# Turning and summing a split matrix on TensorE instead of GpSimd, with the attention rounds written out

### What does this kernel compute?

```python
def _L0_gnn_ref(x, adj, ...):                 # x [32, 256, 128], adj [256, 256]
    h = relu(einsum('ts,bsh->bth', adj, x @ Wg0 + bg0))
    h = relu(einsum('ts,bsh->bth', adj, h @ Wg1 + bg1))
    for p in range(1, 5):                     # LSTMs over windows of p tokens
        nw = Tv // p
        wins = h[:, :nw * p, :].reshape(Bv * nw, p, Hd)
        last = _lstm_last(Wih[p - 1], Whh[p - 1], bih[p - 1], bhh[p - 1], wins)
        h = h.at[:, arange(nw) * p + (p - 1), :].set(last.reshape(Bv, nw, Hd))
    return h

def _L1_gnn_ref(h, W, adj):                   # 4 heads of 32
    q, k, v = split(h @ W)
    scores = einsum('bhid,bhjd->bhij', q, k) / sqrt(32) + where(adj == 0, -inf, 0)
    return einsum('bhij,bhjd->bhid', softmax(scores), v)

x = layernorm(x + _L0_gnn_ref(x, adj, ...))
x = layernorm(x + _L1_gnn_ref(x, W, adj))
```

### What does the change do?

GpSimd no longer adds the parts, and `hsum` is gone. TensorE takes each part of a 128-token chunk as the stationary operand against a rounded identity `ident_r`, and sums the two products in PSUM: four products for each element in place of two transposes. `y_in` and its transfers are gone; TensorE reads the normalised element from `res`. All 36 rounds are written out, and waits on constants take the place of waits on registers.

```diff
+        ident_r = sb("ident_r", [P, P], F32R)
-        hsum = adjT
-        y_in = adj_nat[:].rearrange("p s (c d) -> p s c d", d=D)
...
+        def turn_sum(pe, out, n):
+
+            for c in range(C):
+                for k, h in enumerate((h_hi, h_lo)):
+                    part = h[:].rearrange("q (t b) -> q b t", b=B)[:, n, c * P:(c + 1) * P]
+                    last = pe.matmul(out[:, c * P:(c + 1) * P], part, ident_r[:], start=(k == 0), stop=(k == 1))
+            last.then_inc(s_hT, 1)
...
-                for n in range(3):
-                    sp.wait_ge(y_normed, n + 1)
-                    sp.dma_start(y_in[:, n % 2], tokens_of(n)).then_inc(y_staged[n % 2], 16)
...
-                    if position in (0, 2):
-                        sum_parts(position)
-                        sum_parts(position + 1)
...
-                    if position == 4:
-                        sum_parts(4)
...
+                dve.wait_ge(ident_made, 2)
+                dve.tensor_copy(ident_r[:], ident[:]).then_inc(ident_r_made, 1)
...
                     if position in (2, 4, 6):
                         first = position - 2
                         for n in range(first, min(first + 2, LEAD)):
-                            pe.wait_ge(s_hsum, n + 1)
                             wait(pe, s_y, first)
                             o = T if n == LEAD - 1 else (n - first) * T
-                            for c in range(C):
-                                last = pe.transpose(bank[:, SPARE, o + c * P:o + (c + 1) * P],
-                                                    hsum[:, n % 2, c * P:(c + 1) * P], ident[:])
-                            last.then_inc(s_hT, 1)
+                            turn_sum(pe, bank[:, SPARE, o:o + T], n)
...
-            LOOP_FROM, LOOP_TO = OUT_LAG + 3, B - LEAD
...
-                for r in range(LOOP_FROM):
+                for r in range(B + OUT_LAG):
                     batch_round(r, r % 2)
-                with eng.Fori(0, (LOOP_TO - LOOP_FROM) // 2) as it:
-                    batch_round(it * 2 + LOOP_FROM, 1)
-                    batch_round(it * 2 + LOOP_FROM + 1, 0)
-                for r in range(LOOP_TO, B + OUT_LAG):
-                    batch_round(r, r % 2)
...
-                    if here(r + LEAD - 2):
-                        n = r + LEAD - 2
-                        sp.wait_ge(y_normed, n + 1)
-                        sp.dma_start(y_in[:, 1 - slot], tokens_of(n)).then_inc(y_staged[1 - slot], 16)
...
-                    if here(r + LEAD):
-                        n = r + LEAD
-                        wait_apart(pool, (s_hT, n - 1))
-                        h_b, l_b = parts_of(n)
-                        pool.tensor_tensor(hsum[:, nxt].unsqueeze(1), h_b, l_b, ALU.add).then_inc(s_hsum, 1)
...
-                        pe.wait_ge(y_staged[nxt], 8 * (r + 1) + (8 if nxt else 16))
+                        pe.wait_ge(y_normed, r + 2)
...
-                            last = pe.transpose(bank[:, PSUM_QKV, c * P:(c + 1) * P], y_in[:, nxt, c, :], ident[:])
+                            last = pe.transpose(bank[:, PSUM_QKV, c * P:(c + 1) * P], res[:, (r + 1) * C + c, :], ident[:])
...
-                        pe.wait_ge(s_hsum, n + 1)
                         wait(pe, s_y, n)
-                        for c in range(C):
-                            last = pe.transpose(bank[:, PSUM_O, c * P:(c + 1) * P],
-                                                hsum[:, nxt, c * P:(c + 1) * P], ident[:])
-                        last.then_inc(s_hT, 1)
+                        turn_sum(pe, bank[:, PSUM_O, 0:T], n)
```

More of the change, by code:

```diff
@@ L101, in graph_kernel @@
         rstd = sb("rstd", [P, 2 * C], F32)
-        y_in = adj_nat[:].rearrange("p s (c d) -> p s c d", d=D)
         yT = [bg0_adj]
         qk = [graph_rows[:].rearrange("p k d -> p (k d)")]
-        s_hsum = sem("s_hsum")
+        ident_r_made = sem("ident_r_made")
         s_hT = sem("s_hT")
@@ L119, in graph_kernel @@
         wq_scaled = sem("wq_scaled")
-        y_staged = [sem(f"y_staged{s}") for s in range(2)]
         LEAD = 5
@@ L128, in chunk_of @@
             return res[:, bass.ds(n * C + c, 1), :]
-        def parts_of(n):
-            return [h[:].rearrange("q (t b) -> q b t", b=B)[:, bass.ds(n, 1), :].bitcast(F32) for h in (h_hi, h_lo)]
+        def turn_sum(pe, out, n):
[4 more added lines that the diff above has]
+            last.then_inc(s_hT, 1)
         with ExitStack() as st:
@@ L386, in low_part @@
                     pool.tensor_tensor(dst, full, hi.bitcast(F32), ALU.subtract).then_inc(lo_done[slot], 1)
-                def sum_parts(n):
-                    h_b, l_b = parts_of(n)
[L391 to L394, removed]
                 def normalise(n):
@@ L409, in normalise @@
                     pool.wait_ge(rstd_made, n + 1)
-                    wait(pool, s_yT, n - 1)
                     pool.tensor_tensor(tokens_of(n), y_centred[:], scale, ALU.mult).then_inc(y_normed, 1)
                 def early(position):
-                    if position in (0, 2):
-                        sum_parts(position)
-                        sum_parts(position + 1)
                     if position in (3, 4):
                         normalise(position - 3)
-                    if position == 4:
-                        sum_parts(4)
                     if position == 7:
@@ L840, in early @@
                 def early(position):
+                    if position == 2:
+                        for s in range(2):
+                            pe.wait_ge(hi_done[s], steps_before(SKIPS, 1, 0))
+                            pe.wait_ge(lo_done[s], steps_before(SKIPS, 1, 0))
+                        pe.wait_ge(ident_r_made, 1)
                     if position == 6:
-                        pe.wait_ge(y_staged[0], 16)
+                        pe.wait_ge(y_normed, 1)
                         pe.wait_ge(s_y, LEAD - 1)
                         for c in range(C):
-                            last = pe.transpose(bank[:, SPARE, c * P:(c + 1) * P], y_in[:, 0, c, :], ident[:])
+                            last = pe.transpose(bank[:, SPARE, c * P:(c + 1) * P], res[:, c, :], ident[:])
                         last.then_inc(s_yT, 1)
@@ L932, in here, with waits @@
                 return not isinstance(n, int) or 0 <= n < B
-            def wait_apart(eng, *pairs):
-                eng.wait_ge(ident_made, 2)
+            def waits(eng, *pairs):
                 for semaphore, value in pairs:
@@ L982, in batch_round @@
                         width = cols.stop - cols.start
-                        wait_apart(pool, (moments_made, k), (rstd_made, k - 1))
+                        waits(pool, (moments_made, k), (rstd_made, k - 1))
                         pool.tensor_tensor(var_eps[:, cols], moments[:, nxt, cols, 1],
                                            eps_col[:].broadcast_to([P, width]), ALU.add).then_inc(var_eps_made, 1)
-                        wait_apart(pool, (var_eps_made, k), (y_normed, r + LEAD - 2 if here(r - 1 + LEAD - 2) else 0),
+                        waits(pool, (var_eps_made, k), (y_normed, r + LEAD - 2 if here(r - 1 + LEAD - 2) else 0),
                                    (out_normed, r - OUT_LAG if here(r - 1 - OUT_LAG) else 0))
@@ L993, in batch_round @@
                         scale = rstd[:, 0:C].unsqueeze(2).broadcast_to([P, C, D])
-                        wait_apart(pool, (y_normed, n), (s_yT, n - 1))
+                        waits(pool, (y_normed, n))
                         pool.tensor_tensor(y_centred[:], tokens_of(n), mean, ALU.subtract).then_inc(y_centred_made, 1)
-                        wait_apart(pool, (y_centred_made, n + 1), (rstd_made, k))
+                        waits(pool, (y_centred_made, n + 1), (rstd_made, k))
                         pool.tensor_tensor(tokens_of(n), y_centred[:], scale, ALU.mult).then_inc(y_normed, 1)
@@ L1002, in batch_round @@
                         scale = rstd[:, C:2 * C].unsqueeze(2).broadcast_to([P, C, D])
-                        wait_apart(pool, (out_normed, n))
+                        waits(pool, (out_normed, n))
                         pool.tensor_tensor(centred[:], tokens_of(n), mean, ALU.subtract).then_inc(out_centred, 1)
-                        wait_apart(pool, (out_centred, n + 1), (rstd_made, k),
+                        waits(pool, (out_centred, n + 1), (rstd_made, k),
                                    (out_written[slot], 8 * n - (8 if slot else 0) if here(n - 2) else 0))
@@ L1009, in batch_round @@
                         n = r - 2
-                        wait_apart(pool, (attn_made, n + 1))
+                        waits(pool, (attn_made, n + 1))
                         pool.tensor_tensor(tokens_of(n), tokens_of(n), attn[:, slot], ALU.add).then_inc(sum_made, 1)
@@ L1119, in batch_round @@
                         n = r - SUM_LAG
-                        wait_apart(dve, (sum_made, n + 1), (out_normed, r - OUT_LAG))
+                        waits(dve, (sum_made, n + 1), (out_normed, r - OUT_LAG))
```

(10 more changed lines are left out.)

### What does the profiler show before the change?

One profiled execution on the slowest core, in us unless ns is written; L12 is line 12 of the kernel. 1 busy time (PEld: TensorE's weight loads), 2 busy tenths in 40 slices (PEclk: granted clock), 3 DMA queues, 4 the chain that ended last, 5 costly groups with the idle time before them and its releaser, 6 DMA issues. The chain is left out here.

```text
span 571.2 us, 12634 instructions
## 1 busy us (share of the span) xinstructions
PE 539.4 (94%) x3711; PEld 438.7 (77%) x3711; DVE 448.1 (78%) x1271; ACT 438.6 (77%) x1089; POOL 323.5 (57%) x376
## 2 busy tenths in 40 slices
PE   7799998988999999999999999899999999999983
PEld 6799997655777789888877777777877877777761
DVE  1467775788777877777765788799999999999982
ACT  2477775888666676675856655699999999999992
POOL 2355552466534442423322567658888888888646
PEclk8899999999999999999999999999999999999998
DMA  7900000000000000000000000001111111111101
GB/s 199 290 5 1 1 2 1 1 1 1 0 1 0 1 2 1 1 0 1 0 2 0 1 9 11 29 21 38 48 46 38 37 55 37 37 46 46 49 20 37
DMA packets 18727, 15.91 MB, mean 28 GB/s; under 512 B 1248, under 2 KB 16000, under 8 KB 18688
## 3 DMA queue, kind: packets, MB, share of 16 engines
q1 hardware_dynamic: 18048, 15.14, 9.0%
q10 hardware_dynamic: 640, 0.28, 0.2%
HBM read 7.03 MB, written 4.19 MB: 20 GB/s over the span
## 5 line engine op out<-in xcount | busy, mean ns | idle before, releaser
L1026 ACT ACTIVATE prob<-prob,neg_max 128x256 f32<-128x256 f32 x256 | 140.6, 585 | 0.1
L500 ACT ACTIVATE gate<-bank,bias_half 128x512 f32<-128x512 f32 (+2 forms) x164 | 107.6, 674 | 11.0 <-DVE hid L621 8.3
L386 POOL TENSOR_TENSOR ax_lo<-hid,ax_hi 128x512 fp32r<-128x512 f32 (+2 forms) x32 | 48.1, 1503 | 87.5 <-DVE ax_hi L625 87.5
L666 PE MATMUL bank<-h_hi,w_hi 128*128 128x512 f32 (+2 forms) x230 | 92.6, 402 | 5.3 <-ACT gate L500 4.4
L1077 DVE CUSTOM_DVE_ANT_0 prob<-bank,masked 128x256 f32<-128x256 f32 x256 | 91.5, 414 | 3.3 <-PE bank L1156 3.3
L668 PE MATMUL bank<-h_hi,w_lo 128*128 128x512 f32 (+2 forms) x230 | 90.9, 395 | 0.0
L667 PE MATMUL bank<-h_lo,w_hi 128*128 128x512 f32 (+2 forms) x230 | 90.8, 395 | 0.0
L386 POOL TENSOR_TENSOR h_lo<-hid,h_hi 128x512 fp32r<-128x512 f32 (+2 forms) x34 | 53.9, 1585 | 58.8 <-DVE h_hi L625 58.8
L621 DVE SCALAR_TENSOR_TENSOR hid<-gate,h1b 128x512 f32<-128x512 f32 (+2 forms) x66 | 54.7, 828 | 41.3 <-ACT h1b L507 20.8
L507 ACT ACTIVATE h1b<-cell 128x512 f32<-128x512 f32 (+2 forms) x66 | 39.8, 616 | 60.4 <-DVE cell L611 47.5
L1026 ACT ACTIVATION_READ_ACCUMULATOR prob<-prob,neg_max 128x1 f32 x256 | 71.0, 278 | 0.0
(11 more groups left out here) (131 smaller groups left out, 1303.9 us busy)
## 6 DMA issues: line engine op xcount, KB each, us to landing
adj_nat<-res SPq DMA_DIRECT2D x32, 128.0 KB, 2.0
out_dram<-result SPq DMA_DIRECT2D x32, 128.0 KB, 1.8
res<-in_x_dram SPq DMA_DIRECT2D x1, 512.0 KB, 7.8
adj_nat<-in_adj_dram SPq DMA_DIRECT2D x1, 256.0 KB, 3.2
res<-in_x_dram SPq DMA_DIRECT2D x1, 256.0 KB, 5.6
wqkv<-in_L_gnn_W_dram SPq DMA_DIRECT2D x1, 192.0 KB, 8.6
graph_rows<-in_L_gnn_Wg_dram ACTq DMA_DIRECT2D x2, 64.0 KB, 5.1
graph_rows<-in_L_gnn_bg_dram ACTq DMA_DIRECT2D x2, 64.0 KB, 6.3
```

Of the source, the lines that this page charges most:

```text
L386: pool.tensor_tensor(dst, full, hi.bitcast(F32), ALU.subtract).then_inc(lo_done[slot], 1)
L500: act.activation(gate[:, slot, g, w], bank[:, bank_of(p, seq, slot, g), w], ACT.Tanh, bias=b, scale=1.0 if g == 2 else 0.5).then_inc(gate_ ...
L666: pe.matmul(out_ap, lhs_hi, rhs_hi, start=start, stop=False)
L1026: ins = act.activation(p, p, ACT.Exp, scale=-1.0, bias=neg_max[:, slot, col:col + 1], accum_out=prob_sum[:, slot, col:col + 1])
```

### How fast was the old version?

| | us |
| --- | --- |
| time, median of 3 runs (572.06 to 572.98) | 572.82 |
| the profiled execution's own time | 572.98 |
| its span | 571.2 |
| PE / DVE / ACT / POOL busy in the span | 539.4 / 448.1 / 438.6 / 323.5 |
| PE / DVE / ACT / POOL busy from 425 to 445 us | 20.00 / 18.93 / 20.00 / 16.99 |

### What was expected?

ACT was taken to set the attention stage's pace. Stalls of 3 to 5 us, plus 1.5 in the LSTMs, less 1 to 1.5, were carried as 572.8 + 3.2 = 576 us; forecast 575.5 us, range 568.5 to 581.

### Did it help?

Slower: a run takes 1.9% more time than it did.

The kernel became slower: 582.54 us (580.77 to 583.74) against 572.44 us before in the same comparison, a ratio of 1.019 with a 95% interval of 1.0167 to 1.0214. The profiled execution's span is 582.0 us against 571.2.

A forecast was written before the change was run, and what follows sets the result against it.

The forecast's parts named there:

- the stall of ACT: Attention rounds: ACT would wait 0.1 to 0.2 us in each of 27 rounds turning an element, 3 to 5 us in all.
- The price of the products: TensorE, attention rounds: four products estimated at 0.44 to 0.92 us, say 0.55, against 0.25 for two transposes; 0.3 more each round.
- The room: Attention rounds: 0.14 us between the end of the third head's transposes on TensorE (474.81) and ACT's copy of them (474.95).
- The idle spots: Rival: TensorE's idle spots absorb all four products and ACT never stalls; about 569.5 us; chance of faster by over 0.2% 0.25.
- The LSTM stage: Near the LSTMs' end, five elements turned on a busy TensorE: about 1.5 us more, against 1 to 1.5 us back.
- The credit: LSTM stage: GpSimd loses five sums of about 1.55 us, one perhaps slowing a VectorE cast; 1 to 1.5 us back.
- That the removals bring nothing: Attention stage, 32 rounds: removing GpSimd's 1.08 us sum, the staging transfer and the loop gives about nothing, being off the path.

### Why was the prediction wrong?

The direction was right: slower. The size was not: 575.5 us was forecast, in a range up to 581, and 582.54 was measured, 10.1 us above the kernel before in the same comparison.

**The main cause.** The four products that turn and sum one element take 0.91 us of TensorE in each attention round, 0.69 us more than the two transposes they replace, and TensorE had about 0.28 us of room in a round of 6.18 us. The remaining 0.4 us is paid in each of the 25 measured round intervals that turn an element: 10.06 of the 10.8 us by which the profiled span grew. With GpSimd's sum and the two transposes put back, and the rest of the change kept, the kernel took 570.21 us against 570.37 for the kernel before.

**The step that failed** is the stall of ACT: 0.1 to 0.2 us in each of 27 rounds, 3 to 5 us in all. It was 0.4 us a round. The prediction had it as the added price of the products less TensorE's room, and both were mis-sized: 0.3 us of added price measured 0.69, and 0.14 us of room measured about 0.28. The two errors partly cancel. With 0.91 us for the products and its room unchanged, the prediction's own way of counting gives about 14 us for the rounds. Its terms also add up to more than it carried on: 3 to 5 us, plus 1.5, less 1 to 1.5, is 3.0 to 5.5 us and not 3.2, so the middle is 577 us.

**The price of the products** was the term that missed most. It was estimated at 0.44 to 0.92 us, and 0.55 was used; 0.91 us lies at the upper end. The estimate came from spacings of operands whose columns are neighbours. But the states lie with the batch element innermost, so the 128 tokens of one element are 32 columns, 128 bytes, apart. Read so, a weight load took 0.31 us and the four products filled 0.91 us. With neighbouring columns in their place, which belong to other tokens, the loads took 0.19 us, the products started 0.11 us apart and filled 0.47 us, and the rounds went from 6.58 back to 6.18 us. In the kernel before, GpSimd's sum read the same strided columns and wrote them side by side, so the transposes loaded packed columns, in 0.14 us each. The Trainium skill, "SBUF — State Buffer", section "Door 1: The DMA port swizzle", says that on-chip memory is read in lines of 16 bytes, so that every access to a new line pays a penalty. The trace agrees with it: at a step of 128 bytes each element is on a new line, and the load takes 0.31 us instead of 0.19. No run tried another step, so that the lines are the mechanism is likely and not shown.

**The room** was looked for in the wrong place. The prediction took the 0.14 us between the end of the third head's transposes and ACT's copy of them as the room, and expected ACT to stall behind the products. ACT does wait there, 0.3 us a round. But with the products moved behind those transposes that wait went, others came, and the rounds stayed 6.60 us apart (583.76 us). The limit is not one wait but TensorE's whole round: 6.59 us of work placed end to end, against the 6.15 to 6.18 us in which ACT can do its own. The room is what ACT's round leaves over what TensorE needed before, about 5.90 us (6.59 less the 0.69 added). Two runs bear this out: 0.25 us more than the transposes (neighbouring columns) and 0.24 us more (two strided products, the low part left out) both left the rounds at 6.18 us.

**The idle spots** were named as the way to a faster kernel: if they took up the products, ACT would never stall. Two of them, 0.33 and 0.41 us in each round, were not taken up. They stood at 0.36 and 0.41 us when ACT set the pace, and remained at 0.33 and 0.41 us when TensorE did. They are idle time of the weight loads alone: the records of the products, whose ends are modelled, run through them (PE is busy for 20.00 of 20.00 us). They stand where products on narrow tiles of the array give way to another tile shape. The Trainium skill, "TensorEngine Tiling (Array Packing)", section "Key Properties", says that changing the tiling mode drains TensorE. The trace agrees at these two changes; at the third one, from full to 32-row tiles, the loads pause for 0.11 us only. No run here took the change of shape away, so the drain is the likely reason and not a shown one. The real room was the wait of 0.15 us for ACT's copy of `yT` and a few hundredths of a microsecond at several other groups.

**The LSTM stage** was forecast nearly even: 1.5 us for the products, 1 to 1.5 us back from the five sums. It grew by 1.5 us, from 255.5 to 257.0. Twenty products at 0.22 us in place of ten transposes at about 0.11 are 3.3 us; by that the sums gave back about 1.8. With the low part left out, ten products cost 2.2 us and the stage took 254.8 us, 0.7 less than before, which is the same sum. The credit was about right, and the price under half of what it had to be, for the same reason as above. The guess behind the credit holds too: two VectorE casts that ran beside GpSimd's sums took 1.19 and 1.21 us, 0.43 each without the sums, and 1.19 and 1.22 again with the sums put back. TensorE also stood idle for 0.34 and 0.75 us behind two of the sums in the kernel before, and no longer does.

**That the removals bring nothing** in the attention stage held. GpSimd's sum, the staging transfer and the loop were off the path, because ACT set the pace. The written-out rounds came 6.17 us apart with the sum on GpSimd, and 6.18 without it where the products were cheap enough; in the loop of the kernel before they came 6.19 apart on average.

### What carries over to other kernels?

Before work is moved to an engine, add up its whole round at the spacing of its instructions, and compare that with the engine that sets the pace; a single gap ahead of a single wait tells little, and an idle spot of the same length in every round may not be usable. Price a product by the layout of its stationary operand: a load with a step of 128 bytes kept TensorE twice as long per product (0.91 us for four) as a packed one (0.47). A sum that is free on a GpSimd with time to spare is a poor thing to take away.

### What did the runs show of the hardware?

With the granted clock at 1.00 of full speed (2.4 GHz), fp32r products of 128 columns against the identity are spaced 0.11 us when their stationary columns are neighbours and 0.22 us when they are 128 bytes apart; the step was not varied further, so where between the two the cost begins is open.

Two VectorE casts of 128x512 took about 1.2 us each beside GpSimd's sums of the two parts, and 0.43 us when the sums were gone; with the sums put back they took about 1.2 us again.

The stretch ahead of the LSTMs differs between executions of the same instructions: the first tanh of a cell came at 98.1, 100.6 and 102.9 us in three kernels whose code is the same up to the attention stage. The mean granted clock of the first 14 us was 1.00, 0.88 and 0.82 of full speed in them, and of the next 16 us 1.00, 0.89 and 0.73. Where the mean is lower, the clock stood at 0.50 (1.2 GHz) for a while: in the second and the third it fell between 8 and 10 us, where TensorE was busy for 0.51 and 0.25 us, and was 0.50 from 10 to 12 us. In the first, TensorE was busy for 0.89 us between 8 and 10 us, and the clock stayed at 1.00 (2.4 GHz). Starts of later stages are therefore compared here by their lengths, and not by when they begin.
